# Transposing x into free score banks, with its relu on ScalarE

**Profile.** How to read it: one execution, slowest core, us unless ns; L and a number is a source line. 1 busy time by engine, 2 the same in 40 slices (tenths; PEclk the granted TensorE clock), 3 DMA queues, 4 the chain that set the end, 5 groups by cost and what they waited for, 6 DMA issues and landing times.

```text
span 1114.6 us, 51383 instructions
## 1 busy us (share of the span) xinstructions
PE 1059.9 (95%) x22188; PEld 904.6 (81%) x22188; DVE 953.3 (86%) x1727; ACT 872.6 (78%) x1157; POOL 918.7 (82%) x1032
## 2 busy tenths in 40 slices
PE   5799999999999999999999999999999999999997
PEld 3688888878888788887888878888788888888876
DVE  4798888989899888998889988899888988888884
ACT  2687888878787788887888778887787878888884
POOL 2698888888799887998878888788978889788795
PEclk9899999999999999999999999999999999999999
DMA  8640414515135142342424333332334414125101
GB/s 234 191 118 20 118 51 113 144 24 125 39 107 134 41 116 78 88 107 50 106 80 113 79 78 78 106 98 69 86 81 115 103 45 116 51 78 134 38 16 59
DMA packets 70367, 101.10 MB, mean 91 GB/s; under 512 B 10496, under 2 KB 36352, under 8 KB 70144
## 3 DMA queue, kind: packets, MB, share of 16 engines
q1 hardware_dynamic: 70144, 97.82, 33.6%
HBM read 22.28 MB, written 8.39 MB: 28 GB/s over the span
## 4 chain that ended last, share of the span: by engine, by line
PE 89%; DVE 5%; issue 3%; SPq 1%; ACT 1%; DMA 1%; DVEq 0%; ACTq 0%
PE work L464 25%; PE scores L448 21%; PE work L490 20%; PE work L381 10%; PE work L408 5%; PE work L476 4%; PE work L392 3%; DVE ring L649 2%; SPq L231 1%; ACT probs_t L759 1%; DVE minus_mean L578 1%; PE work L364 1%; DVE stats L568 0%; DVE full L612 0%; DVE var_eps L579 0%
## 5 line engine op out<-in xcount | busy, mean ns | idle before, releaser
L649 DVE CUSTOM_DVE_ANT_0 ring<-scores,mask 128x1024 f32<-128x1024 f32 x512 | 605.0, 1218 | 63.8 <-PE scores L448 59.5
L464 PEld LDWEIGHTS work<-ident,ring 64*128 64x128 f32 x8192 | 311.8, 139 | 135.1 <-DVE h_t L605 31.7
L757 ACT COPY probs_t<-work 128x1024 f32<-128x1024 f32 x288 | 291.0, 1010 | 164.4 <-PE work L464 161.5
L464 PE MATMUL work<-ident,ring 64*128 64x64 f32 x8192 | 351.1, 225 | 31.5 <-DVE h_t L605 20.5
L806 POOL TENSOR_SCALAR ring<-ring,rowmin 128x1024 f32<-128x1024 f32 x224 | 252.1, 1125 | 127.2 <-DVE rowmin L649 123.7
L448 PE MATMUL scores<-k,q 64*128 64x512 f32 x2048 | 344.6, 433 | 9.6 <-DMA k<-ring 9.2
L747 ACT ACTIVATE ring<-ring,rowmin 128x1024 f32<-128x1024 f32 x288 | 330.8, 1149 | 14.5 <-DVE rowmin L649 14.5
L814 POOL TENSOR_TENSOR pair_sum<-probs_t 128x512 f32<-128x512 f32 x224 | 291.3, 1300 | 9.6 <-ACT probs_t L759 9.6
L759 ACT ACTIVATE probs_t<-work 128x1024 f32<-128x1024 f32 x224 | 229.5, 1025 | 40.1 <-PE work L464 37.2
L490 PE MATMUL work<-probs_t,v 128*32 128x128 f32 x8192 | 247.0, 273 | 0.0
L490 PEld LDWEIGHTS work<-probs_t,v 128*32 128x32 f32 x8192 | 226.3, 110 | 0.0
(11 more groups left out here) (51 smaller groups left out, 725.9 us busy)
## 6 DMA issues: line engine op xcount, KB each, us to landing
q<-split SPq DMA_DIRECT2D x248, 128.0 KB, 2.7
k<-split SPq DMA_DIRECT2D x240, 128.0 KB, 2.8
xh<-in_x_dram SPq DMA_DIRECT2D x32, 256.0 KB, 4.3
res<-in_x_dram SPq DMA_DIRECT2D x32, 256.0 KB, 3.3
out_dram<-res SPq DMA_DIRECT2D x32, 256.0 KB, 2.6
mask<-in_adj_dram SPq DMA_DIRECT2D x8, 512.0 KB, 6.7
k<-ring SPq DMA_DIRECT2D x16, 128.0 KB, 2.9
q<-ring SPq DMA_DIRECT2D x8, 128.0 KB, 2.8
```

The source lines that it names most:

```text
L464: mm = pe.transpose(banks[:, r, t * QP:(t + 1) * QP], ring[rows, u % RING, t * P:(t + 1) * P], ident[rows, rows])
L649: dve.tensor_tensor_reduce(ring[:, slot, :], scores[u % 2][:, :], mask[:, half * QT + qt, :], 1.0, 3.4e38, ALU.add, ALU.min, rowmin[:, slo ...
L757: act.copy(dst, work[WORK_OF[j]][:, :, :]).then_inc(block_taken, 1)
```

**Starting point.**

| | before |
|---|---|
| time, median of 3 | 1118.16 us (1117.47 to 1118.35) |
| the profiled execution, its own time | 1116.44 us |
| its span | 1114.6 us |
| granted TensorE clock, mean | 0.995 |
| PE busy | 1059.9 us (95%) |
| PEld busy | 904.6 us (81%) |
| DVE busy | 953.3 us (86%) |
| ACT busy | 872.6 us (78%) |
| POOL busy | 918.7 us (82%) |

**Computes.**

```python
# x: (8, 1024, 256) f32, adj: (1024, 1024)
h = jnp.maximum(_layernorm(x, axis=-1), 0.0)
q = (h @ Wq + bq).reshape(b, n, H, HD)      # k and v likewise
scores = jnp.einsum('bqhd,bkhd->bhqk', q, k) / jnp.sqrt(jnp.float32(HD))
scores = scores + (1.0 - adj)[None, None, :, :] * -1000000000.0
attn = jax.nn.softmax(scores, axis=-1)
out = jnp.einsum('bhqk,bkhd->bqhd', attn, v).reshape(b, n, d)
x = x + (out @ Wo + bo)
```

**Modification.** The transposes of x leave the work tile and go to the score tile of unit u+5, once VectorE has taken that unit's scores from it. PE makes them behind the first half of the group's other piece, and waits for the relu behind the second half, ahead of the scores of unit u+7. ScalarE takes the relu, between the second and the third block of the group, where VectorE took it before. The layer norm steps of VectorE move from the middle to the end of their groups and get other groups: for the first two quarters of x they are made in groups 12 to 15 one batch earlier, with the root and the normalising in group 15 and in group 3 of the next; the loads of those quarters are issued earlier too.

```diff
--- before.py
+++ after.py
@@ -72,7 +72,10 @@
     FIRST_SPLIT = {("k", (0, 0)): RING - 3, ("q", 0): RING - 2, ("k", (0, 1)): RING - 1}
 
 
-    NORM = [(1, 2), (3, 4), (5, 6), (6, 7)]
+
+    NORM = [(2, 1, 1, 5, 7), (3, 1, 6, 7, 8), (0, 2, 12, 13, 15), (1, 2, 14, 15, 19)]
+
+    NORM_FIRST = [(0, 1, 0, 1, 3), (1, 1, 2, 3, 5), (2, 1, 4, 5, 7), (3, 1, 6, 7, 8), (0, 2, 12, 13, 15), (1, 2, 14, 15, 19)]
 
     NTH = {"h": {q: q + 1 for q in range(QUARTERS)},
            "qk": {("k", (0, 0)): 1, ("q", 0): 2, ("k", (0, 1)): 3, ("q", 1): 4, ("k", (1, 0)): 5, ("k", (1, 1)): 6,
@@ -91,6 +94,13 @@
 
         return [(w, a, off) for w, a, off in (LAST if last else PREP)[n]
                 if not (first and (off < 0 or off == 0 and (w, a) in FIRST) or last and off > 0)]
+
+
+    def norm_of(b, n, place):
+
+        entries = [(e, b) for e in (NORM_FIRST if b == 0 else NORM)]
+        before = [(e, b - 1) for e in (NORM_FIRST if b == 1 else NORM)] if b > 0 else []
+        return [(e[0], c + e[1]) for e, c in before + entries if e[place] == n + GROUPS * (b - c) and c + e[1] < B]
 
     def wait_for(eng, semaphore, count):
 
@@ -286,7 +296,8 @@
             def batch(b, first, last):
                 if not last:
                     for q in range(QUARTERS):
-                        load_x(b + 1, q)
+                        if first or q >= 2:
+                            load_x(b + 1, q)
                 spread(b, "q", 1)
                 if not first:
                     store_y(b - 1, 1, 0)
@@ -298,6 +309,9 @@
                 for p in range(2):
                     load_res(b, 0, p)
                 spread(b, "q", 3)
+                if b + 2 < B:
+                    for q in range(2):
+                        load_x(b + 2, q)
                 if not last:
                     spread(b + 1, "k", (0, 0))
                     spread(b + 1, "q", 0)
@@ -350,21 +364,6 @@
 
 
             def prep_half(b, what, arg, pair, second, count):
-
-                if what == "h":
-                    if second:
-                        return
-
-                    wait_for(pe, xn_ready, nth(b, "h", arg))
-                    for c in range(G):
-                        for t in range(2):
-                            for r in range(2):
-                                rows = slice(r * QP, (r + 1) * QP)
-                                at = 2 * P + (2 * c + t) * QP
-                                mm = pe.transpose(pair[:, r, at:at + QP], xh[rows, arg, t, c * P:(c + 1) * P],
-                                                  ident[rows, rows])
-                    mm.then_inc(product["h"], 1)
-                    return
 
                 if second:
 
@@ -413,6 +412,18 @@
                     mm.then_inc(half_product, 1)
 
 
+            def transpose_x(b, arg, banks):
+
+                wait_for(pe, xn_ready, nth(b, "h", arg))
+                for c in range(G):
+                    for t in range(2):
+                        for r in range(2):
+                            rows = slice(r * QP, (r + 1) * QP)
+                            at = r * QH + (2 * c + t) * QP
+                            mm = pe.transpose(banks[:, at:at + QP], xh[rows, arg, t, c * P:(c + 1) * P], ident[rows, rows])
+                mm.then_inc(product["h"], 1)
+
+
             def halves_of(b, n):
 
                 groups = [(c, m) for c in range(b + 1) for m in range(GROUPS if c < b else min(n + 1, GROUPS))]
@@ -428,7 +439,7 @@
                 if what in "qk":
                     wait_for(pe, full_ready, nth_full(b, what, arg))
                 else:
-                    wait_for(pe, {"h": h_ready, "v": v_ready, "o": y_ready}[what], nth(b, what, arg))
+                    wait_for(pe, {"v": v_ready, "o": y_ready}[what], nth(b, what, arg))
 
             def score(b, u):
 
@@ -531,17 +542,27 @@
 
                     wait_for(pe, block_taken, U * b + u + 1)
                     for what, arg, off in prep_of(n, first, last):
-                        prep_half(b + off, what, arg, work[0], False, None)
+                        if what != "h":
+                            prep_half(b + off, what, arg, work[0], False, None)
+                    for what, arg, off in prep_of(n, first, last):
+                        if what == "h":
+                            wait_for(pe, masked_ready, U * b + u + AHEAD + 1)
+                            transpose_x(b + off, arg, scores[(u + AHEAD) % 2])
 
                     wait_for(pe, block_taken, U * b + u + 2)
                     transposes(b, u + 2)
                     for what, arg, off in prep_of(n, first, last):
-                        prep_half(b + off, what, arg, work[0], True, halves_of(b, n))
+                        if what != "h":
+                            prep_half(b + off, what, arg, work[0], True, halves_of(b, n))
+                    for what, arg, off in prep_of(n, first, last):
+                        if what == "h":
+                            wait_for(pe, h_ready, nth(b + off, what, arg))
                     score_ahead(u + AHEAD + 2)
                     score_ahead(u + AHEAD + 3)
 
                     for what, arg, off in prep_of(n, first, last):
-                        prep_banks_free(b + off, what, arg)
+                        if what != "h":
+                            prep_banks_free(b + off, what, arg)
                     transposes(b, u + 3)
 
                     wait_for(pe, block_taken, U * b + u + 3)
@@ -598,14 +619,7 @@
 
             def prep_out(b, what, arg, pair):
 
-                if what == "h":
-                    for c in range(G):
-                        at = 2 * P + c * P
-                        dst = h_t[:, c, arg * 2 * P:(arg + 1) * 2 * P].rearrange("p (t r i) -> p r t i", t=2, r=2)
-                        relu = dve.tensor_scalar(dst, pair[:, :, at:at + P].rearrange("p r (t i) -> p r t i", t=2),
-                                                 0.0, None, ALU.max)
-                    relu.then_inc(h_ready, 1)
-                elif what in "qk":
+                if what in "qk":
                     g = arg // HALVES if what == "q" else arg[0]
 
                     wait_for(dve, split_ready, nth(b, what, arg) - 1)
@@ -686,31 +700,28 @@
                         mask_and_min(b + 1, u - U)
 
                 def norm_at(n):
-                    if not last:
-                        for q, (statistics, aggregate) in enumerate(NORM):
-                            if n == aggregate:
-                                norm_step(b + 1, q, 2)
-                                norm_step(b + 1, q, 3)
-                            if n == statistics:
-                                norm_step(b + 1, q, 0)
-                                norm_step(b + 1, q, 1)
+                    for q, c in norm_of(b, n, 3):
+                        norm_step(c, q, 2)
+                        norm_step(c, q, 3)
+                    for q, c in norm_of(b, n, 2):
+                        norm_step(c, q, 0)
+                        norm_step(c, q, 1)
 
                 for n in range(GROUPS):
                     u = HG * n
                     mask_ahead(u + AHEAD)
                     mask_ahead(u + AHEAD + 1)
-                    norm_at(n)
-
                     for what, arg, off in prep_of(n, first, last):
-                        wait_for(dve, product["qk" if what in "qk" else what], nth(b + off, what, arg))
-                    for what, arg, off in prep_of(n, first, last):
-                        prep_out(b + off, what, arg, work[0])
+                        if what != "h":
+                            wait_for(dve, product["qk" if what in "qk" else what], nth(b + off, what, arg))
+                            prep_out(b + off, what, arg, work[0])
                     mask_ahead(u + AHEAD + 2)
                     mask_ahead(u + AHEAD + 3)
                     if n > 0 or not first:
                         scale_attention(b - (n == 0), (n - 1) % GROUPS)
                     for what, arg, off in prep_of(n, first, last):
                         low_part(b + off, what, arg)
+                    norm_at(n)
 
             for b in range(B):
                 batch(b, b == 0, b == B - 1)
@@ -732,6 +743,15 @@
                     act.activation(split_for(0, what, arg)[:, 0, :], bank, ACT.Identity,
                                    bias=(bq_sb if what == "q" else bk_sb)[:, g:g + 1]).then_inc(hi_ready, 1)
 
+            def h_out(b, arg, banks):
+
+                wait_for(act, product["h"], nth(b, "h", arg))
+                for c in range(G):
+                    dst = h_t[:, c, arg * 2 * P:(arg + 1) * 2 * P].rearrange("p (t r i) -> p r t i", t=2, r=2)
+                    src = banks.rearrange("p (r n) -> p r n", r=2)[:, :, c * P:(c + 1) * P]
+                    relu = act.activation(dst, src.rearrange("p r (t i) -> p r t i", t=2), ACT.Relu)
+                relu.then_inc(h_ready, 1)
+
             def high_part(b, what, arg):
 
                 if what in "qk":
@@ -781,6 +801,9 @@
```

(10 more changed lines are left out.)

**Effect.** Faster: a run takes 2.4% less time than it did.

The changed kernel took 1090.28 us (median, 1090.08 to 1090.83), the kernel before, measured beside it, 1117.82 us: a ratio of 0.9755, 95% interval 0.9738 to 0.9772.

A forecast was written before the change was run, and what follows sets the result against it. TensorE was taken to bound the steady groups, with PE waiting for the relu in the 28 that transpose x. A 21 us gain less 8 us for ScalarE's delay, nothing for norm steps, made 13 us: 1105 us, range 1098 to 1113.

The forecast's parts named there:

- a gain of 21 us from that wait: In the 28 groups that transpose x, PE no longer waits for VectorE's relu: 0.75 us less each, 21 us in all.
- the delay of ScalarE: ScalarE, given the relus, finishes its later takes late: 0.2 to 0.4 us a group, 8 us lost over 28 groups.
- layer norm's move: The moved norm steps fill idle time of VectorE and GpSimd and count for nothing.
- out of the work tile and off VectorE: The relu, 0.76 us a group, leaves both tile and engine, so PE should go straight on in groups transposing x.
- the third take of a group: ScalarE's third take moves from 510.84 to about 512.0, just when PE wants that tile for the sums.
- the fourth 0.3 us after PE could go on: ScalarE's fourth take ends about 0.3 us after PE could start the next group.
- the group with three exponentials: There ScalarE is busy 7.99 us already and would need 8.8.
- The ceiling: Groups transposing x could at best fall from 9.20 us to about 8.45: 21 us at most, 1097 us.

**Why the prediction was wrong.**

The direction was right, and so was the mechanism of the larger part of the gain. Each of 28 groups stood some 0.72 us because VectorE's relu of x and its output of the group's other product both came behind PE's last product, out of banks that they shared, and ahead of the next transposes. The time was 1090.28 us, where 1105 and at least 1098 had been forecast. The forecast was a gain of 21 us from that wait, less 8 us for the delay of ScalarE, plus nothing for layer norm's move. All three terms were off, and all three in the same direction. The lengths of groups below are from one start of the attention product to the next, by the traces.

**The main cause is the bank and not the engine.** With x transposed into a drained score tile and the relu left on VectorE, the kernel took 1089.91 us, all of the gain. With the relu on ScalarE but x in the work tile, it took 1112.11 us (one run), where the layer norm move alone had given 1111.25: nothing. In its own banks the relu may run while PE still works on the other product, in time in which either engine would have waited. The prediction said this only halfway ("out of the work tile and off VectorE") and went on to price the engine.

**Layer norm's move counted for nothing in the forecast, and gave 6.5 us by itself, 8.1 us on top of the relu's move.** Alone it took the kernel to 1111.25 us; the relu's move without it took 1098.39, against 1090.28 with both. So this is the term that carried the time out of the predicted range: without it the kernel was just inside. The prediction's reason, that the moved steps fill idle time of VectorE and GpSimd, looked at where the steps go and not at where they had stood. In the kernel before, they stood on VectorE between the masks and the output that frees the work tile. The timeline of the kernel before shows what I had not looked for (I had read only the groups that transpose x):

```profile
475.50 1.27 POOL L814 TENSOR_TENSOR pair_sum<-probs_t 128x512 f32<-128x512 f32 x1
...
475.64 1.16 DVE L578 TENSOR_SCALAR minus_mean<-moments 128x2 f32<-128x2 f32 x1
...
476.79 0.74 DVE L612 TENSOR_SCALAR full<-work,bq_sb 128x512 f32<-128x512 f32 x1
...
477.58 0.71 PE L464 MATMUL work<-ident,ring 64*128 64x64 f32 x16 [0.48 <-DVE full L612]
```

An instruction on two elements a partition, 0.17 us elsewhere, takes 1.16 us, the output waits for it, and PE stands 0.48 us for the output. That group, group 4 of its batch (groups counted from 0), fell from 8.67 to 8.12 us, and groups 3 and 6, which had layer norm steps too, from 8.19 and 8.44 to 8.12: 5.7 us over the batches. Of the 8.1 us most of the rest lies in group 7, where these steps cost 1.7 us over the run once the relu was out of the way; that part is in the 23.9 us below as well. The place inside the group did the 5.7 us: with the steps at the ends, but in the old groups, groups 3, 4 and 6 are at 8.12 or 8.13 as well. But the choice of groups was needed too: with the steps of two quarters at one end, the next group, which now needs an early mask, went to 9.51 us, and the kernel took 1097.41.

**ScalarE's delay was mis-sized: 8 us taken off, 2.8 us measured.** ScalarE takes each transposed block out of its work tile, and the relu stands in front of the third of these takes. The forecast was that the third take of a group would end just when PE wants the tile for the sums, and the fourth 0.3 us after PE could go on. The first half held: it ended 0.19 us ahead. The second was wrong by more than 0.5 us: the fourth ended 0.24 us before PE began the next group (502.84 and 503.08). A part of this is overlap. Behind the third take come an exponential, its read of the row sum and the fourth take, 1.17 + 0.21 + 1.03 = 2.41 us end to end, but the trace shows 2.05 us together (500.79 to 502.84), since ScalarE's instructions start some 0.1 us before the one in front is over. For the rest of the 0.5 us the prediction has no sum that could be compared. So the relu on ScalarE made no wait in its own groups. That the margin was real and thin is shown by a second relu: 1105.20 us, 14.9 us more, with PE waiting 10.1 us in 28 places for the third take. The term that was real lies elsewhere, in the group behind the one in which ScalarE makes three exponentials: 8.13 us became 8.53, 7 x 0.40 = 2.8 us. The prediction had named the group with three exponentials, and spread its cost over all 28.

**The ceiling was 3 us too small.** I took 0.75 us a group, from 9.20 us down to PE's busy time, put at 8.45; the window that I had read it from has 8.48. That busy time of a group with a wait in it was no floor: the groups came to 8.37 us, with PE busy 8.37 of them. And the first of the four had been at 9.32 before in most batches, as layer norm's steps stood in it too. In all they fell by 23.9 us, 0.85 a group. Why PE's busy time itself fell by 0.1 us, the traces do not show.

**The start costs 1.3 us**, which nobody had forecast: the first attention product begins at 50.27 us and not at 48.95. This works against the gain. With the relu's move alone it began 0.9 us later as well, and with layer norm's alone 2.4 us later; what part of it is the change and what is the spread of the loads at the start, these single traces don't tell.

**What to carry to other kernels.**

Where an output step must wait for a shared PSUM bank, look for a bank that is idle at that moment (here a score tile between its mask and its next scores) before you look for another engine: the free bank lets the step begin early, in time that both engines have. When work is moved to an engine with slack, write out its timeline through the next points at which someone waits for it, with the starts and ends of the trace, rather than adding durations and taking a share off; and put the cost only in the groups in which the margin is gone. Put short steps behind the output that frees a resource of the bottleneck, and look at what waits behind their new place: here the steps of two quarters at one end cost 7.3 us.

**What the runs showed of the hardware.**

A VectorE instruction of two elements a partition could take as long as GpSimd's large one beside it. `minus_mean`, 128 x 2 elements, SBUF to SBUF, took 0.17 us at least and 1.16 to 1.30 us in many places. There it ended within 0.03 us of the end of GpSimd's `pair_sum`: at 476.80 against 476.77 in the kernel before, at 490.36 against 490.34 with the steps in the old groups at the ends. After the change it is still long in some batches, and PE does not wait for it:

```profile
479.08 0.93 DVE L599 TENSOR_SCALAR minus_mean<-moments 128x2 f32<-128x2 f32 x1
```

```profile
478.71 1.28 POOL L837 TENSOR_TENSOR pair_sum<-probs_t 128x512 f32<-128x512 f32 x1
```

It ends at 480.01, `pair_sum` at 479.99. The mask, with one input in PSUM, kept to 1.20 to 1.23 us over all 512. The page "SBUF — State Buffer" of the Trainium skill, section "Who interferes with whom", describes an exclusive lock on a port pair that VectorE, in its two-port modes, shares with GpSimd, held for a whole instruction, with the second to come fully blocked. The ends that fall together agree with this. But not every overlap held it: in six batches of the kernel before, `minus_mean` took 0.17 us while GpSimd was normalising x (222.02 to 222.19, GpSimd's instruction 221.90 to 222.45), and in five of the six the next one, `var_eps`, was long instead (222.10 to 222.48). Which mode these instructions ran in no trace here shows, and no run took GpSimd's sums away to test the lock by itself.
